# Attention rows: both kv products in one piece, x's copy on VectorE, statistics behind the last stack copy

### What is the reference?

```python
proj = jnp.einsum('bhnd,fd->bhnf', x, rf) / jnp.sqrt(jnp.float32(NUM_FEATURES))
norm = jnp.linalg.norm(x, axis=-1, keepdims=True)
...
q_prime = _feature_map(q, random_features)      # exp(proj - norm)
k_prime = _feature_map(k, random_features)
kv = jnp.einsum('bhnf,bhnd->bhfd', k_prime, v)
normalizer = jnp.einsum('bhnf,bhf->bhn', q_prime, k_prime.sum(axis=2))
out = jnp.einsum('bhnf,bhfd->bhnd', q_prime, kv)
out = out / (normalizer[..., None] + 1e-06)
...
x = x + 0.5 * _L0_ffn_ref(_layernorm(x, axis=-1), ...)
x = x + _L0_attn_ref(_layernorm(x, axis=-1), ...)
x = x + 0.5 * _L0_ffn_ref(_layernorm(x, axis=-1), ...)
```

### What does the change do?

On TensorE both halves of `kv_product` follow `o_product` of the row before directly, ahead of `q_unit` 0 and 1; `q_unit` 2 goes behind the transposes of the next row's k stacks; `k_unit` 1 of the next row goes ahead of `projection`. On ScalarE `norms` goes ahead of `o_copy`, and `kv_copy` ahead of the exponentials of q; `x_t_copy` leaves the list. On VectorE `x_t_copy` stands between the two stack copies, and `att_stats` (the statistics of row a+3) moves behind the second one, ahead of `add_projection` and `kv_mask`.

```diff
--- before.py
+++ after.py
@@ -780,23 +780,22 @@
                     y_copy(CHUNKS - 1)
                 if has(a, 1):
                     norm_logs(a + 1)
+                if has(a, 1):
+                    norms(a + 1)
                 if has(a, -1):
                     o_copy(a - 1)
-                if has(a, 1):
-                    norms(a + 1)
                 if has(a, 0):
+                    kv_copy(a)
                     q_features(a, 0)
                     q_features(a, 1)
-                    kv_copy(a)
                 if has(a, 1):
                     stack_copy(a + 1, 2)
                 if has(a, 0):
                     q_features(a, 2)
+                if has(a, 0):
                     q_features(a, 3)
                 if has(a, -1):
                     on_copy(a - 1)
-                if has(a, 2):
-                    x_t_copy(a + 2)
                 if has(a, 1):
                     stack_copy(a + 1, 0)
 
@@ -1096,6 +1095,12 @@
                 tt(qk_stack[:, t, :, 32:64], bank[:, 0:2 * H].rearrange("p (g d) -> p g d", g=2 * QG),
                    qk_stack[:, t, :, 0:32].bitcast(F32), ALU.subtract).then_inc(stack_lo_ready, 1)
 
+            def x_t_copy(a):
+
+                dve.wait_ge(xt_ready, a + (LN_ATT + 1 + XT_CREDIT))
+                dve.wait_ge(qkv_ready, 2 * a)
+                nc.vector.tensor_copy(x_t[:], T2[:, 0:BT]).then_inc(xta_ready, 1)
+
             def v_copy(a, t, p):
                 dve.wait_ge(squares_ready, 2 * a + (t + 1))
                 dve.wait_ge(kv_ready, 2 * a + (2 - 4 + KV_CREDIT))
@@ -1180,17 +1185,13 @@
                     stack_copy(a + 1, 3)
                 if first_row(a):
                     add_y(CHUNKS - 1, CHUNKS - 1, pC)
-                if has(a, 3):
-                    att_stats(a + 3)
-                elif a == ROWS - 3:
-
-                    dve.wait_ge(att_x_done, 2)
-                    ln_stats(LN_FFN2, 0, TILES)
                 if last(a + 1):
                     dve.wait_ge(xt_ready, LN_FFN2 + 1 + XT_CREDIT)
                     dve.wait_ge(logits_ready, CHUNKS)
                     dve.wait_ge(xlo_ready, CHUNKS)
                     nc.vector.tensor_copy(xt_sb[:], T2[:])
+                if has(a, 2):
+                    x_t_copy(a + 2)
                 if last(a):
                     route(CHUNKS, 4, 8)
                 if has(a, 1):
@@ -1198,6 +1199,12 @@
                 if first_row(a):
 
                     dve.wait_ge(ffn_x_done, CHUNKS)
+                if has(a, 3):
+                    att_stats(a + 3)
+                elif a == ROWS - 3:
+
+                    dve.wait_ge(att_x_done, 2)
+                    ln_stats(LN_FFN2, 0, TILES)
                 if has(a, -1):
                     add_projection(a - 1)
                 if has(a, 0):
@@ -1565,24 +1572,25 @@
                     o_product(a - 1)
                 if has(a, 0):
 
+                    kv_product(a, 0, p)
+                    kv_product(a, 1, p)
+
                     pe.wait_ge(qk_even_ready, 2 * a + 2)
                     q_unit(a, 0)
-                    kv_product(a, 0, p)
                 if last(a):
                     scores_to_tokens(CHUNKS, T0[:])
                 if has(a, 0):
                     q_unit(a, 1)
-                    kv_product(a, 1, p)
                 if has(a, -1):
                     transpose_o(a - 1)
-                if has(a, 0):
-
-                    pe.wait_ge(qk_odd_ready, 2 * a + 2)
-                    q_unit(a, 2)
                 if has(a, 1):
                     k_stack_parts(a + 1)
                     transpose_stack(a + 1, 2)
                     transpose_stack(a + 1, 3)
+                if has(a, 0):
+
+                    pe.wait_ge(qk_odd_ready, 2 * a + 2)
+                    q_unit(a, 2)
                 if first_row(a):
                     transpose_y(CHUNKS - 1, pC)
                 if has(a, 2):
@@ -1610,10 +1618,10 @@
                     transpose_stack(a + 1, 1)
                 if has(a, 0):
                     transpose_kv(a)
+                if has(a, 1):
+                    k_unit(a + 1, 1)
                 if has(a, -1):
                     projection(a - 1)
-                if has(a, 1):
-                    k_unit(a + 1, 1)
                 if has(a, 2):
                     qkv_product(a + 2)
```

### Where does the old version spend its time?

The page is one execution under the profiler, slowest core; times in us unless marked ns, Lnnn a source line. Parts: engine busy times, 40 slices in busy tenths (PEclk is TensorE's granted clock), DMA queues, the critical chain, the costliest instruction groups (busy, mean ns, idle before and its releaser), DMA issues.

```text
span 517.4 us, 11534 instructions
## 1 busy us (share of the span) xinstructions
PE 482.6 (93%) x3088; PEld 369.0 (71%) x3088; DVE 397.2 (77%) x1193; ACT 382.6 (74%) x770; POOL 283.5 (55%) x318
## 2 busy tenths in 40 slices
PE   0699999999997999999999999888999999999995
PEld 0467787787785777676777777655778778778784
DVE  4586988988989566777777777678889898887863
ACT  4377877877864489989898989756787787786552
POOL 3566676766775562213132222737667677675563
PEclk9989999999998899999999999999999999999999
DMA  5085563471561700000000000007527446257261
GB/s 201 23 186 146 111 162 76 89 165 44 121 143 23 165 1 1 2 2 0 0 0 0 0 1 2 1 4 163 119 70 162 107 98 165 70 116 172 64 137 42
DMA packets 25600, 40.83 MB, mean 79 GB/s; under 512 B 3288, under 2 KB 8800, under 8 KB 25568
## 3 DMA queue, kind: packets, MB, share of 16 engines
q1 hardware_dynamic: 25136, 38.69, 32.1%
q10 hardware_dynamic: 432, 1.77, 0.9%
HBM read 37.83 MB, written 2.62 MB: 78 GB/s over the span
## 4 chain that ended last, share of the span: by engine, by line
PE 76%; DVE 8%; issue 6%; ACT 4%; POOL 3%; DMA 2%; POOLq 0%; SPq 0%; DVEq 0%; ACTq 0%
PE pG L1244 6%; PE pY L1244 5%; PE pG L1246 5%; PE pG L1245 5%; PE pY L1246 5%; PE pY L1245 5%; PE T L1459 4%; PE T L1444 4%; PE pG L1484 4%; PE pU L1244 3%; PE pU L1246 3%; PE pU L1245 3%; PE pU L1498 3%; PE pU L1520 3%; PE pG L1475 3%
## 5 line engine op out<-in xcount | busy, mean ns | idle before, releaser
L486 POOL TENSOR_TENSOR gated_lo<-gated,gated_hi 128x512 fp32r<-128x512 f32 x144 | 185.7, 1293 | 86.2 <-ACT gated_hi L572 85.8
L572 ACT ACTIVATE gated_hi<-gated 128x512 fp32r<-128x512 f32 x144 | 90.7, 630 | 69.3 <-DVE gated L994 68.5
L665 ACT ACTIVATE silu_g<-pG 128x512 f32<-128x512 f32 x128 | 75.6, 590 | 2.3 <-PE pG L1246 2.0
L988 DVE TENSOR_TENSOR pU<-pU,silu_g 128x512 f32<-128x512 f32 x80 | 55.9, 699 | 23.4 <-PE pU L1246 18.4
L1244 PE MATMUL pG<-x_hi,w_hi 128*128 (+1 forms) x144 | 65.4, 454 | 5.2 <-ACT silu_s L659 2.6
L994 DVE TENSOR_TENSOR gated<-pU,cw 128x512 f32<-128x512 f32 x80 | 55.3, 691 | 9.4 <-issue 3.3
L1244 PE MATMUL pY<-gated_hi,w_hi 128*128 128x512 f32 x144 | 57.5, 399 | 2.2 <-POOL gated_lo L486 2.0
L1246 PE MATMUL pG<-x_hi,w_lo 128*128 (+1 forms) x144 | 57.8, 401 | 0.0
L1245 PE MATMUL pG<-x_lo,w_hi 128*128 (+1 forms) x144 | 57.6, 400 | 0.0
L1246 PE MATMUL pY<-gated_hi,w_lo 128*128 128x512 f32 x144 | 56.7, 393 | 0.0
L1245 PE MATMUL pY<-gated_lo,w_hi 128*128 128x512 f32 x144 | 56.4, 392 | 0.0
(11 more groups left out here) (146 smaller groups left out, 1122.7 us busy)
## 6 DMA issues: line engine op xcount, KB each, us to landing
cw<-combine_rows SPq DMA_DIRECT2D x128, 256.0 KB, 5.5
X<-x_dram SPq DMA_DIRECT2D x8, 256.0 KB, 2.7
out_dram<-X SPq DMA_DIRECT2D x8, 256.0 KB, 2.1
exp_k<-wall_dram ACTq DMA_DIRECT2D x1, 576.0 KB, 5.2
silu_g<-wall_dram ACTq DMA_DIRECT2D x1, 576.0 KB, 6.7
gated<-wall_dram ACTq DMA_DIRECT2D x1, 576.0 KB, 8.0
combine_rows<-cwt SPq DMA_DIRECT2D x16, 32.0 KB, 1.8
wqkv_sb<-wqkv_dram SPq DMA_DIRECT2D x1, 192.0 KB, 6.9
```

The lines of the kernel that those rows point to most:

```text
L486: nc.gpsimd.tensor_tensor(gated_lo[:, j % 3], gated[:, j % 3], gated_hi[:, j % 3].bitcast(F32), ALU.subtract).then_inc(gated_lo_done, 1)
L572: return nc.scalar.activation(o, i, ACT.Copy)
L665: nc.scalar.activation(silu_g[:, (j - 1) % 4], pG[:, j % 2], ACT.Silu).then_inc(silu_done, 1)
L988: tt(up, up, silu_g[:, (j - 1) % 4], ALU.mult).then_inc(s_used, 1)
```

### How long did it take before?

| what | before |
|---|---|
| time, median of 3 runs | 516.81 us (516.75 to 517.7) |
| time of the profiled execution | 519.17 us, span 517.4 us |
| granted clock of TensorE, mean | 0.99 |
| TensorE busy with products | 482.6 us (93%) |
| VectorE busy | 397.2 us (77%) |
| ScalarE busy | 382.6 us (74%) |
| GpSimd busy | 283.5 us (55%) |
| share of TensorE in the chain that ended last | 76% |

### What was expected?

The prediction took a loop through TensorE and ScalarE to bound the attention rows; 0.35 us a row, less a little, over 14 full rows gives 4.5 us, from 516.8 to 512.3 us, between 509.3 and 516.6.

### Did it help?

Change in run time: -0.9%.

| what | before | after |
|---|---|---|
| first timing, median | 516.75 us (5 runs) | 512.90 us (5 runs), ratio 0.991, 95% interval 0.9883 to 0.9937 |
| timed again, median | 517.07 us (7 runs) | 509.84 us (4 runs), ratio 0.9865, 95% interval 0.9844 to 0.9887 |
| span of the profiled execution | 517.4 us | 511.1 us |
| granted clock of TensorE, mean | 0.990 | 0.983 |

The account below looks back on a forecast made before the run.

Parts of the forecast that it names:

- The period is a loop through TensorE and ScalarE: Steady attention rows, 8.96 us: last exponentials of k, TensorE's run to the qkv product, ScalarE's copies and squares, exponentials again.
- TensorE loses two switches and fills the 0.41 us wait: Around the kv products: first kv product fills the 0.41 us exp_k wait, switches of 0.25 and 0.20 us go.
- the new wait for the fourth exp_k: TensorE, second kv product: it must now wait for the fourth exp_k, a gap of an estimated 0.4 us.
- The start of o's transposes: TensorE, each row: estimated 0.4 to 0.5 us sooner, with the qkv product about 0.35 us sooner.
- ScalarE can bear the later q products: ScalarE: q products up to 1 us later; copies and norms fill the time, 0.75 us was idle before the stack copy.
- ScalarE loses x's copy, 0.38 us: Attention rows: ScalarE loses this 0.38 us copy and VectorE gets it, at about 0.4 us.
- The statistics ahead of kv_mask just fit: VectorE: kv_mask ends an estimated 0.5 us later, within 0.86 us idle before the next row's first subtraction.
- over 14 full rows: The sum: 0.35 us a row, less a little the next wait takes back, over these rows gives 4.5 us.
- Slower, if the q products queue behind the fourth exp_k: Attention rows: this and statistics delaying kv_mask until o_product waits add 0.15 us a row, 518.9 us; chance of slower 0.14.

### Why was the prediction right, and where it was not?

The main cause of the measured outcome is the new order on TensorE and ScalarE in a steady attention row: it shortens the row from 8.96 to 8.29 us. With the order alone, x's copy and the statistics left as before, the row takes 8.33 us and the kernel 509.7 us; with the copy and the statistics alone the row takes 8.97 us and the kernel 521.6 us, against 517.65 us of before in the same session. What keeps the gain at 3.9 us (7.2 us when timed again) in place of some 10 us is, for the most part, a loss in rows 14 and 15, where TensorE waits 1.7 us for GpSimd's normalized x and its granted clock then goes from 2.4 to 1.2 GHz for about 10 us. With that x made on VectorE instead, these two rows take 17.8 in place of 22.8 us, and the kernel takes 506.95 us, against 517.65 us of before in the same session.

- **The period is a loop through TensorE and ScalarE, from the last exponentials of k to the qkv product and back.** Right. From the end of the fourth exp_k to the transposes of o it went from 1.74 to 1.06 us, from there to the qkv product it stayed at 4.0 us, and ScalarE now waits 0.39 us for the qkv product.
- **TensorE loses two switches and fills the 0.41 us wait; 0.35 us a row.** The mechanism was right and the term was mis-sized: a row gained 0.66 us. The switches were counted wrong. With the products of o and both kv products in one piece there is one switch left, the one out of it, where the kernel before had four around the kv products (0.25, 0.20, 0.25 and 0.20 us) behind the wait of 0.41 us: 1.31 us in all fell to 0.20. The prediction took only two of them, 0.45 us, as gone, and did not list the fourth. And the new wait for the fourth exp_k, which I had put at 0.4 us, sits inside the 32 small products and is at most about 0.3 us (their loads take 1.02 us, where twice 16 took 0.76). The start of o's transposes, 0.68 us sooner where 0.4 to 0.5 was forecast, passed through to the qkv product in full; I had let only 0.35 us pass.
- **ScalarE can bear the later q products, since the copies fill the time and the stack transposes come ahead of q_unit 2.** Right, and it needed the whole reordering. With the kv products side by side alone, the row took 8.76 us: q_unit 2 then waited 0.25 us for the first exponentials of q, and the stack transposes stood behind it. Which of the other moves brings the remaining 0.4 us was not tried one by one.
- **ScalarE loses x's copy, 0.38 us.** In the sum this was not priced by itself, and it is worth about 0.03 us a row (8.33 to 8.29, with the statistics in their old place in both kernels): ScalarE's busy time was not the limit.
- **The statistics ahead of kv_mask just fit.** Right for the steady rows, where VectorE's idle 0.86 us went to 0.18. For the last rows, which the prediction never looked at, this is the step that failed: "over 14 full rows" took the two rows at the end as unchanged. The statistics behind the second stack copy delay add_projection, that delays GpSimd's addition of the bias and the rstd after it, and with the rows shorter TensorE is at the transposes before the normalized x is ready. The later statistics and the shorter rows both take part: with the statistics and x's copy moved and the rows as long as before, TensorE waited 1.17 us for it, and with the new order alone 0.76 us. With the statistics alone put back, the wait is 0.97 us in place of 1.7, the clock stays up, the row still takes 8.29 us, and the kernel takes 506.93 us, where the changed kernel took 509.84 us in the same session.
- **Slower, if the q products queue behind the fourth exp_k and the statistics hold the mask product until the products of o wait for it.** This did not come in the steady rows, where TensorE's only wait is the 0.20 us of the switch. In row 14 the products of o waited 0.25 us for the mask.
- **The time, 512.3 us against 512.9 measured.** That it came so close is luck. Two errors of the sum worked against each other: the 13 row intervals before the last two gained 8.8 us in the trace, not 4.5, and rows 14 and 15 gave 2.6 back. That leaves 6.2 us, where 4.5 was forecast. The first timing gained 3.9 us and the second 7.2, at 509.84 us; the two traces differ by 3.3 us ahead of the first mask product and by 0.1 us in the rows.

The clock is not a function of one wait. In the traces it fell after waits for xn of 1.7 us (twice), of 1.17 us (copy and statistics alone) and of 0.76 us (order alone, where the mean clocks of the other four runs, 0.989 and more, speak against a fall), and it stayed up after 0.97 us (statistics put back) and 0.30 us (kv products side by side alone). In all of them TensorE waits a second time soon after, 0.6 to 1.2 us, for VectorE's `on`. So that the wait for xn is a cause is shown by taking it away; from what length on it costs a fall in every run stays open. The Trainium skill (TensorE: Matmul & The Clock Gate, Part 1: The HAM clock gate) says that the clock is gated to half when the engine has been idle and released by activity. The granted 0.50 here agrees with the half. The idle time agrees less well: TensorE's longest single wait before the fall was 1.71 us, it had been at work 2.29 of 4 us, and with the statistics put back 2.02 of 4 us brought no fall.

### What carries over to other kernels?

Where one engine mixes narrow tiled products with full-width ones, put the narrow ones in one piece and let them fill the wait that stood between; then look at what the displaced products feed, or the next queue takes the gain back. Read the rows at the ends of a software pipeline separately from the steady ones: they hold work that the loop body doesn't have, and what the loop gets shorter can turn up there as a wait for whoever was just in time before. A short wait on TensorE can cost more than its length if the granted clock falls after it: here the wait of 1.7 us and the fall together cost 5.0 us, 2.9 of them the fall's, and moving four small operations from GpSimd (3.15 us) to VectorE (1.10 us) took that back. And where an execution varies in parts that a change does not touch, measure the change between two marks of its own stage in the trace, besides the time of the whole.

### What did the runs show of the hardware?

- The granted clock of an engine that is 93% busy over the span fell to 0.50 for about 10 us at one place, after 4 us in which TensorE had been at work 2.29 us; with the statistics put back it stayed at 1.00 after 2.02 of 4 us. While it was down, 12 of the 32-column products of o took 1.54 us by the timeline, and 16 of them 1.07 us at full clock.
- Four normalizations of 128x128 take 3.15 us on GpSimd and 1.10 us on VectorE.
- The same kernel came out at 512.9 and 509.8 us in two sessions, with before at 516.75 and 517.07. In the traces, the falls of the clock in the first feed-forward layer differ in length (at about 25 us) or are absent (at about 164 us, in one trace), in stretches that no kernel here changes. The traces of the two sessions differ by 3.3 us ahead of the first mask product, 1.8 us before the fall at about 166 us and 1.6 from there on; what makes the falls come and go was not tried.
